# A six-layer decoder on one core: first loads in four groups, and another order of the first expert products

### Which function is being tuned?

```python
# x: 8 x 128 tokens of width 256; six layers, each x = layernorm(x + layer(x))
x = _layernorm(x + _L0_attn_ref(x, ...))        # A: causal attention, 16 heads of 16
x = _layernorm(x + _L0_xattn_ref(x, ctx, ...))  # B: cross attention to ctx, 16 groups
x = _layernorm(x + _L0_ffn_ref(x, ...))         # C: 64 experts of 96 units, top 8
x = _layernorm(x + _L1_attn_ref(x, ...))        # D: gated linear attention, rotary
x = _layernorm(x + _L1_xattn_ref(x, ctx, ...))  # E: windowed attention, 32 heads of 8
x = _layernorm(x + _L1_ffn_ref(x, ...))         # F: 8 experts of 176 units, top 2, and a shared one of 704
# an MoE layer: probs = softmax(x @ router); combine = the top k probs, scaled to a sum of 1
#   out = sum over experts e of combine[:, e] * ((silu(x @ gate_e) * (x @ up_e)) @ down_e)
```

### What was edited?

The loads of layer A come in four groups A0 to A3, each with a semaphore of its own, in this order: two items' tokens (transposed), the mask and the key weights; value and query weights; the mask, identities, two items' rows and the output weights; the other six items' tokens. The constant with ones for `v` is not loaded but written by GpSimd. The masked biases of B are computed at step 6 in place of step 2. In the MoE layers, the products of blocks 0 and 1 stand in another order between the routing steps, gate and up of one half can be issued apart, ScalarE's steps are ordered to match, and the first down product of each bank clears it (`start`) in place of four products with zeros. (Declaration and filling of the constants that are no longer used are cut below.)

```diff
-        def weight(layer, name):
+        def weight(layer, name, group=None):
...
-            loads.setdefault(layer, []).append((t, src))
+            loads.setdefault(group or layer, []).append((t, src))
...
-        XT = const("A", "x_t")
-        hmask = const("A", "head_mask")
-
+        XT = sb("c_x_t", [P, C, T])
+        loads["A0"] = [(XT[:, :, 0:2 * P], a["x_t"][:, :, 0:2 * P])]
+        hmask = const("A0", "head_mask")
         causal = const("A2", "causal_bf16", BF16)
         ident16 = const("A2", "ident_bf16", BF16)
         ident = const("A2", "ident")
-        X = const("A2", "x_rows")
+        X = sb("c_x_rows", [P, B, D])
+        loads["A2"].append((X[:, 0:2, :], a["x_rows"][:, 0:2, :]))
+        loads["A3"] = [(XT[:, :, 2 * P:], a["x_t"][:, :, 2 * P:]), (X[:, 2:, :], a["x_rows"][:, 2:, :])]
...
-        for layer, names in (("A", "wq wk wv bq bk bv wo bo"),
-                             ("B", "wfc bfc wq wk wv bq bk bv wr"),
+        for group, names in (("A0", "wk bk"), ("A1", "wv bv wq bq"), ("A2", "bo wo")):
+            for n in names.split():
+                weight("A", n, group)
+        for layer, names in (("B", "wfc bfc wq wk wv bq bk bv wr"),
...
-        for u in range(2):
-            loads["A"].append((v[u], a["A_ones_v"]))
...
-            load_weights("A")
-            load_weights("A2")
+            for group in ("A0", "A1", "A2", "A3"):
+                load_weights(group)
             load_weights("B")
             moe_loads(sp, "C")
...
+                if i == 2:
+                    loaded(pe, "A3")
                 pe_T(pe, PT[0][:, D:2 * D], W[L, "wk"], sources(i)[1]).then_inc(S("kps"), 1)
...
                 elif i == 1:
                     pe.wait_ge(S("v"), 1)
+                else:
+                    loaded(pe, "A1")
                 pe_rows(pe, PT[1][:, 0:D], W[L, "wv"], sources(i)[1]).then_inc(S("vps"), 1)
...
-            loaded(pe, "A")
+            loaded(pe, "A0")
             for t in range(2 * B + 5):
...
                     ref_rows(t - 4)
+                if t == 2 * B + 3:
+                    pe.wait_ge(S("pc"), 8 * B)
+                    pe_gate_up(pe, "C", 0, 0, 0, (0,))
                 if lo:
...
                     pe_logits(pe, "B", (5,))
-                    pe.wait_ge(S("pc"), 8 * B)
-                    pe_gate_up(pe, "C", 0, 0, 0)
...
-        def pe_gate_up(pe, L, x, u, t):
+        def pe_gate_up(pe, L, x, u, t, parts=(0, 1)):
...
-            for s in range(2):
+            for s in parts:
...
-                    for w, x_ in ((wh, ah), (wl, ah), (wh, al)):
+                    for i, (w, x_) in enumerate(((wh, ah), (wl, ah), (wh, al))):
                         mm = pe.matmul(Y[:, 2 * m + t, :], w[u][:, (4 + m) * P:(5 + m) * P],
-                                       x_[t][:, :], start=False, stop=False, skip_group_check=True)
+                                       x_[t][:, :], start=(first(x) and i == 0), stop=False, skip_group_check=True)
                 mm.then_inc(S("m_down"), 1)
 
             pe_combine_T(pe, BEFORE[L], 0)
             pe_logits(pe, BEFORE[L], (B - 1,))
             pe_token_weights(pe, L, 0, 0)
             pe_token_weights(pe, L, 1, 0)
-            gate_up(0, 0, 1)
-            gate_up(1, 1, 0)
+            if L == "C":
+                pe_gate_up(pe, L, 0, 0, 0, (1,))
+            pe_gate_up(pe, L, 0, 0, 1, (0,))
             pe_combine_T(pe, BEFORE[L], 1)
+            pe_gate_up(pe, L, 0, 0, 1, (1,))
             pe_token_weights(pe, L, 0, 1)
             pe_token_weights(pe, L, 1, 1)
-            before_done(pe, L)
-
-            pe.wait_ge(S("zero16"), 1)
-            pe.wait_ge(S("m_spread"), 4 * (L == "F") + 4)
-            for m in range(4):
-                pe.matmul(Y[:, m, :], ident16[:, :], zero16[:, :], start=True, stop=False, skip_group_check=True)
+            gate_up(1, 1, 0)
+            pe.wait_ge(S("m_spread"), 4 * (L == "F") + 2)
             down(0, 0, 0)
             gate_up(1, 1, 1)
+            before_done(pe, L)
+            pe.wait_ge(S("m_spread"), 4 * (L == "F") + 4)
             down(0, 0, 1)
...
+                if i == 0:
+                    loaded(act, "A1")
...
-            loaded(act, "A")
+            loaded(act, "A0")
...
             act_combine_T(act, BEFORE[L], 1)
+            high(0, 0)
             act_token_weights(act, L, 0, 1, 3)
+            gate(0, 1)
             act_token_weights(act, L, 1, 1, 4)
+            high(0, 1)
             before_done(act, L)
-            high(0, 0)
-            gate(0, 1)
-            high(0, 1)
...
-                loaded(dve, L)
+                loaded(dve, "A0" if L == "A" else L)
...
+                if i == 0:
+                    loaded(dve, "A1")
+                    dve.wait_ge(S("v_one"), 4)
...
-                if t == 2:
+                if t == 6:
                     masked_biases(1)
...
+                if L == "A" and b == 2:
+                    loaded(pool, "A3")
...
-            loaded(pool, "A")
+            for u in range(2):
+                pool.memset(v[u][:, :], 0.0).then_inc(S("v_one"), 1)
+            pool.wait_ge(S("v_one"), 2)
+            for u in range(2):
+                pool.memset(v[u][:, :].rearrange("p (h w) -> p h w", w=VW)[:, :, DH0:DH0 + 1], 1.0).then_inc(S("v_one"), 1)
             residual(0)
```

More of the change, by code:

```diff
@@ L192, in build @@
         al = [sb(f"al{u}", [P, HALF], F32R) for u in range(2)]
-        zero16 = sb("zero16", [P, HALF], BF16)
         ysb = e
@@ L1853, in _ @@
         def _(dve):
-            dve.memset(zero16[:, :], 0.0).then_inc(S("zero16"), 1)
             dve_self_cross(dve)
@@ L2038, in constants @@
     c["ident_bf16"] = bf16(np.eye(P))
[L2040 to L2043, removed]
     spread = np.arange(2 * P) // RUN["C"]
@@ L2047, in constants @@
     c["sel_F"] = (np.arange(E1)[:, None] == np.arange(P)[None, :] // RUN["F"]).astype(np.float32)
-    c["A_ones_v"] = ones_col(H0, DH0)
     inv = np.float32(1.0) / np.float32(10000.0) ** (np.arange(0, DH0, 2, dtype=np.float32) / np.float32(DH0))
```

### What did one profiled run look like?

One profiled execution on the slowest core, in us unless ns is written; L12 is line 12 of the kernel. 1 busy time (PEld: TensorE's weight loads), 2 busy tenths in 40 slices (PEclk: granted clock), 3 DMA queues, 4 the chain that ended last, 5 costly groups with the idle time before them and its releaser, 6 DMA issues.

```text
span 1085.9 us, 18386 instructions
## 1 busy us (share of the span) xinstructions
PE 993.8 (92%) x6139; PEld 785.1 (72%) x6148; DVE 617.8 (57%) x1035; ACT 430.2 (40%) x839; POOL 319.8 (29%) x530
## 2 busy tenths in 40 slices
PE   4999997969999999999999689868999998999994
PEld 3778885658888888888888335557787776688883
DVE  2666777435555555555556457554555563455555
ACT  2777785413223223223222223224555554323221
POOL 0033124214443443443444301110000014234431
PEclk9999998989999999999999789978999999899998
DMA  8000000464333333333330000011111101264511
GB/s 298 2 2 2 2 2 2 94 177 140 129 115 117 110 111 119 107 110 120 109 106 15 9 1 1 17 27 27 25 25 31 32 11 59 59 183 106 120 31 39
DMA packets 36950, 75.74 MB, mean 70 GB/s; under 512 B 6844, under 2 KB 17960, under 8 KB 36498
## 3 DMA queue, kind: packets, MB, share of 16 engines
q1 hardware_dynamic: 36606, 74.77, 23.8%
q0 software_dynamic: 288, 0.23, 0.2%
HBM read 67.80 MB, written 2.40 MB: 65 GB/s over the span
## 4 chain that ended last, share of the span: by engine, by line
PE 81%; SPq 5%; DVE 5%; issue 3%; DMA 2%; ACT 2%; POOL 1%; DVEq 0%; POOLq 0%; ACTq 0%
PE ps L995 31%; PE ps L1012 15%; PE ps L411 4%; PE ps L628 3%; PE ps L418 3%; PE ps L493 3%; SPq L364 2%; SPq L320 2%; PE ps L861 2%; PE ps L485 2%; PE ps L524 2%; PE ps L745 1%; PE ps L836 1%; PE ps L840 1%; PE ps L796 1%
## 5 line engine op out<-in xcount | busy, mean ns | idle before, releaser
L995 PE MATMUL ps<-shared 128*128 128x512 f32 x1560 | 381.2, 394 | 9.5 <-POOL shared L1979 9.5
L995 PEld LDWEIGHTS ps<-shared 128*128 128x128 f32 x1560 | 296.9, 191 | 74.0 <-issue 11.7
L1397 ACT ACTIVATE shared<-pT 128x512 fp32r<-128x512 f32 x130 | 82.1, 632 | 287.4 <-DVE pT L1815 287.4
L1977 POOL CAST shared<-wraw 128x512 fp32r<-128x512 f32 (+1 forms) x130 | 92.0, 708 | 315.1 <-PE ps L1012 288.5
L1818 DVE TENSOR_TENSOR al<-pT,shared 128x512 fp32r<-128x512 f32 x130 | 117.1, 901 | 104.3 <-ACT shared L1397 104.3
L1012 PE MATMUL ps<-shared 128*128 128x512 f32 x520 | 162.4, 394 | 1.3 <-DVE al L1818 1.2
L1807 DVE TENSOR_TENSOR e<-e,ps 128x512 f32<-128x512 f32 x130 | 89.3, 687 | 128.4 <-PE ps L995 128.1
L1979 POOL TENSOR_TENSOR shared<-wraw,shared 128x512 fp32r<-128x512 f32 (+1 forms) x130 | 132.3, 1017 | 10.4
L1873 POOL TENSOR_SCALAR newton<-agg 128x1 f32<-128x1 f32 (+1 forms) x36 | 9.1, 254 | 384.1 <-DVE agg L1442 357.5
L1012 PEld LDWEIGHTS ps<-shared 128*128 128x128 f32 x520 | 98.4, 190 | 23.4 <-DVE al L1818 2.1
L1391 ACT ACTIVATE e<-ps 128x512 f32<-128x512 f32 x130 | 77.7, 597 | 84.3 <-PE ps L995 84.2
(11 more groups left out here) (225 smaller groups left out, 1447.5 us busy)
## 6 DMA issues: line engine op xcount, KB each, us to landing
kbd<-combine_C SPq DMA_DIRECT2D x46, 512.0 KB
wraw<-in_C_w SPq DMA_DIRECT2D x48, 384.0 KB, 8.1
kbd<-combine_F SPq DMA_DIRECT2D x15, 512.0 KB
wraw<-in_F_w SPq DMA_DIRECT2D x17, 384.0 KB, 7.1
kbd<-kbd SPq DMA_DIRECT2D x96, 32.0 KB, 1.9
kT<-kbd SPq DMA_DIRECT2D x48, 32.0 KB, 1.8
c_x_t<-in_x_t SPq DMA_DIRECT2D x1, 1024.0 KB, 4.9
c_x_rows<-in_x_rows SPq DMA_DIRECT2D x1, 1024.0 KB, 7.0
```

The costliest lines, as they stand in the source:

```text
L995: mm = pe.matmul(GU[t][s], w[u][:, (c * 2 + s) * P:(c * 2 + s + 1) * P], xx[:, c, t * HALF:(t + 1) * HALF], start=(i == 0), stop=(i == 5))
L1397: act.activation(ah[t][:, :], a2[t], ACT.Copy).then_inc(S("ah"), 1)
L1977: pool.tensor_copy(wh[u][:, lo:hi], wraw[k][:, lo:hi]).then_inc(S("m_wh"), 1)
```

### How long did it take before?

| | before |
|---|---|
| median of 3 runs | 1089.61 us (1089.28 to 1089.79) |
| profiled execution: time, span | 1087.74 us, 1085.9 us |
| TensorE matmul busy | 993.8 us, 92% |
| VectorE, ScalarE, GpSimd busy | 57%, 40%, 29% |
| chain that ended last, largest shares | PE 81%, SPq 5%, DVE 5%, issue 3% |
| 1 MB load of c_x_t, issue to landing | 4.9 us |
| TensorE idle in front of L995 for the split weights (GpSimd L1979) | 9.5 us |

### What did the forecast say?

TensorE was busy 92% of the span, but taken to bound only the second MoE layer; loads bound the start, the DMA-issuing queue's chain the first MoE layer. 6.7 + 3.5 + 4 = 14.2 us gave 1075.4 us, in 1070.5 to 1081.0.

### Did it help?

The kernel now needs 1.1% less time.

| | before | after |
|---|---|---|
| median | 1089.44 us (4 runs, 1085.05 to 1089.79) | 1077.49 us (4 runs, 1072.10 to 1078.75) |
| ratio | | 0.9890, 95% interval 0.9847 to 0.9932 |
| profiled execution: time, span | 1087.74 us, 1085.9 us | 1076.67 us, 1074.8 us |

The kernel is 12 us faster by these runs; 14.2 us were forecast. Timed once more in a later job (9 runs, beside 17 of the kernel before), its median was 1074.68 us against 1087.01, which is 12.3 us less; the ratio over all runs of that job, 0.9906 (0.9877 to 0.9936), makes it 10.2 us.

A forecast was written before the change was run, and what follows sets the result against it.

The forecast's parts named there:

- three terms: Gains summed by the prediction: 6.7 us at the start, 3.5 us in the first MoE layer, about 4 us in the second.
- The start was to bring 6.7 us: Kernel start: first matmul near 5.7 us, not 12.42, after a smaller first load group; chain behind unchanged; about 6.7 us.
- were to come 3.5 us earlier: First MoE layer: fewer products ahead of cT's transposes bring cT 3.5 us earlier, bounded by routing steps and a slower clock.
- a slower clock: First MoE layer: named with the routing steps as a bound on cT's gain, taken as 3.5 us; no separate size given.
- Behind cT nothing counts: First MoE layer: the DMA-issuing queue's chain ends TensorE's wait 36.5 us after cT's second half; removing products after cT gains nothing.
- the gain was to be about 4 us: Second MoE layer, bounded by TensorE: waits of 0.68 and 1.16 us and zero products of 1.49 us go; about 4 us.
- Of the time at the lower clock some was to come back: Second MoE layer: part of the slow-clock time may return, 7.36 us for 24 products against 5.88 in the first layer.

### Why was the prediction right, and where it wasn't?

The total was forecast well (1075.4 us; 1077.49 measured first, 1074.68 on the second occasion), two of its three terms held in kind, and one was wrong. **The kernel got faster because TensorE begins on the first tokens 6.9 us earlier, worth 5.1 us at the first attention scores (14.24 us, not 19.38), and because the last layer's start, where TensorE itself sets the pace, takes 20.57 us, not 24.11.** That is 8.6 us in one pair of traces; by the means of eight traces the two stretches are worth 5.8 and 4.5 us, of the 10 to 12 measured.

1. *The start was to bring 6.7 us, with an unchanged chain behind the first product.* The first product came at 5.52 us (5.7 was forecast), but the chain behind it did not stay as it was: it waits 0.59 us for the second group of loads, and the same products took nearly twice as long as in the old kernel (2.08 us for 1.16, 1.91 for 1.03). The granted clock reads 1.00 there in both kernels, so that this is the lower clock is inferred from the durations. The term was 5.1 us in that pair of traces. Over eight traces the first scores start at 13.6 to 14.3 us with the new loads and at 19.2 to 21.0 with the old, 5.8 us apart in the mean; in one of the three old starts these products were slow too (2.07 us), so not all of the loss is the change's. (The Trainium skill, page "TensorE: Matmul & The Clock Gate", Part 1, says that the array's clock has two levels, 1.2 and 2.4 GHz, and that activity releases the lower one. The traces agree where their rows report the lower level: the four products of the token weights in the first MoE layer took 3.71 us at a granted clock of 0.50, and 1.98 us at 1.00.)

2. *In the first MoE layer the transposed token weights (cT) were to come 3.5 us earlier, because fewer products stand ahead of them.* This step failed. From the last transposed rows of the layer ahead to the second transposes into cT it took 18.4 us, and 18.1 before; with this layer's order alone changed in the old kernel 18.3, and the time was 1.0015 of the old (0.9982 to 1.0048). Half of the products were indeed moved out of the way, but behind the six left in the earlier place TensorE waits, 1.61 us at last, and the clock falls a second time. (With all twelve there it worked without a pause from 185 to 190 us, at a clock of 0.50, and the clock rose right behind.) After that wait the four products of the token weights take 3.71 us and 12 gate and up products 5.37, at a granted clock of 0.50 to 0.55. The prediction had priced what is moved at its old durations, by its rows half of 4.72 and half of 5.88 us, and cut this to 3.5 us for the routing steps and "a slower clock" without working either out. With 13 products that nothing reads put into the waits the clock stayed at 1.00, the same products took 1.98 and 2.96 us, and the stretch fell to 14.0 us. That is 4.1 us below the old kernel's, more than the term forecast: the clock took it.

3. *Behind cT nothing counts in the first MoE layer, since a chain on the issuing queue ends TensorE's long wait.* Right: from cT's transposes to the first product after the wait it took 35.4 to 37.7 us in all eight traces, whichever order TensorE had, and also with 5.13 us of products that nothing reads added, which only shortened the wait, from 8.5 to 2.80 us. So removing the zero products there can have brought nothing.

4. *In the last layer the gain was to be about 4 us.* It was 3.5 in that pair of traces: the two waits of 0.68 and 1.16 us and the zero products of 1.49 us are gone, 3.3 us by the prediction's rows. Of the time at the lower clock some was to come back in the 24 first products. They take longer instead (2.93, 2.58 and 3.06 us, 8.57 together, for 7.36), but the lower clock no longer comes a second time behind the waits, where the second block's last 12 gate and up products take 2.88 us and not 3.69. All five traces with the new order there take 18.9 to 22.0 us for this stretch, the three with the old one 24.1 to 25.8.

5. *What the sum did not have* is the clock in code that the change doesn't touch. In the first pair of traces layer D took 66.7 us and not 70.0, which made up for most of the missing 3.5 us: before, the granted clock was 0.66 in a stretch where it was 1.00 after. In the second trace of the changed kernel D took 72.8 us, and 66.7 with the loads alone changed, so this belongs to the run and not to the change. That the total came out near the forecast is in part this luck.

Left open: whether the whole is worth more than its parts. By the second timing's interval it is 7.0 to 13.4 us, and the timed parts (the loads, the first MoE layer's order and the last one's, each alone: ratios 0.9966, 1.0015 and 0.9975, each uncertain by 0.3 to 0.4%) don't decide it. The means of the traces leave little over, but they are means of three and five. Open too is why the clock falls behind the wait of 1.61 us in the first MoE layer: with the 13 products put in, it stayed at 1.00 over a pause of 1.67 us.

### What carries over to other kernels?

Products that are moved off a path can take the clock with them: here what stood behind the pause ran at half speed (5.37 us for 12 products, 2.96 with the pauses filled). So price the rest at the duration of the lower clock, and look at the granted clock of the stretch after the move. Where a long wait is ended by a chain on another queue, only what brings that chain's first step forward counts; here 5.13 us of work behind it were free in a wait of 8.5. Where runs of one kernel spread more than the change is worth, measure between fixed points in the traces, and check that stretches of unchanged code agree before a difference is credited to the change.

### What did the runs show of the hardware that was not expected?

Twenty-five runs of the kernel before, on one chip in one job, took 1078.13 to 1093.12 us; their mean granted clock fell from 0.966 at the shortest to 0.950 at the longest. The same instructions get the full clock back sooner or later from run to run: layer D took 66.7 to 72.8 us, layers A and B 162.8 to 163.1 or 167.4 to 167.6 us from the first scores on. (The Trainium skill, page "TensorE: Matmul & The Clock Gate", Part 1, says that the number of products at the lower clock at a kernel's start differs between runs of one kernel. The traces agree: with the old loads, the second use of the key weights took 1.16 us in two traces and 2.07 us in a third.) And eight bfloat16 products that nothing reads, 1.73 us in all, delayed nothing in a pause of 1.61 us: the transposes behind them began 7.9 us behind the last reference rows of layer B, with them and without.
